# Accumulating x into the stored output: issued behind the chunk's own store, not one sample later

### What does this kernel compute?

```python
def _L0_conv_ref(x, ...):
    pooled = jnp.mean(x, axis=(2, 3))
    h = jax.nn.relu((pooled @ fc_w.T - abn_m) * (abn_g / jnp.sqrt(abn_v + EPS)) + abn_b)
    ch_att = jax.nn.sigmoid(h @ ch_w.T + ch_b)
    fl_att = jax.nn.sigmoid(h @ fl_w.T + fl_b)
    kn_att = jax.nn.softmax(h @ kn_w.T + kn_b, axis=1)
    agg_w = jnp.einsum('bk,koc->boc', kn_att, weight)
    y = jnp.einsum('bchw,boc->bohw', x * ch_att[:, :, None, None], agg_w)
    y = y * fl_att[:, :, None, None]
    inv = bn_g / jnp.sqrt(bn_v + EPS)
    return (y - bn_m[None, :, None, None]) * inv[None, :, None, None] + bn_b[None, :, None, None]

x = x + _L0_conv_ref(_gn(x), ...)      # _gn: group norm, 32 groups
```

### What was edited?

The wait of GpSimd for the evacuation of the second sample's chunk is taken out, so an accumulation is issued as soon as the store of its own chunk is complete. Nothing else is changed.

```diff
             def residual(s):
 
                 cols = slice(s * COLS, (s + 1) * COLS)
-                pool.wait_ge(evac_done, BANKS + CT * (CHUNKS + s + 1))
                 pool.wait_ge(chunk_out[s], 16)
                 pool.dma_start(out_d[0, :, :, cols], x_d[0, :, :, cols], accum_op=ALU.add).then_inc(residual_in, 16)
```

### What did one profiled run look like?

How to read it: one execution, slowest core, us unless ns; L and a number is a source line. 1 busy time by engine, 2 the same in 40 slices (tenths; PEclk the granted TensorE clock), 3 DMA queues, 4 the chain that set the end, 5 groups by cost and what they waited for, 6 DMA issues and landing times.

```text
span 2099.0 us, 33089 instructions
## 1 busy us (share of the span) xinstructions
PE 2054.8 (98%) x10848; PEld 1061.3 (51%) x10848; DVE 1897.1 (90%) x3063; ACT 1726.2 (82%) x2307; POOL 11.2 (1%) x20
## 2 busy tenths in 40 slices
PE   4999999999999999999999999999999999999999
PEld 2544455555555555555555555555555555555554
DVE  8888999999999999999999999999999999999974
ACT  5878788888888888888888888888888888888885
POOL 0000000000000000000000000000000000000000
PEclk9999999999999999999999999999999999999999
DMA  9679656566556565556655565665565655566522
GB/s 350 213 199 240 211 200 203 198 207 207 192 192 210 202 208 200 194 192 210 210 198 205 190 206 198 210 203 195 197 208 194 210 197 204 193 209 208 178 106 106
DMA packets 241612, 422.52 MB, mean 201 GB/s; under 512 B 7472, under 2 KB 240432, under 8 KB 241584
## 3 DMA queue, kind: packets, MB, share of 16 engines
q1 hardware_dynamic: 237888, 415.74, 58.1%
q0 software_dynamic: 3696, 6.42, 1.9%
HBM read 216.61 MB, written 211.94 MB: 204 GB/s over the span
## 4 chain that ended last, share of the span: by engine, by line
PE 92%; DMA 4%; DVE 3%; ACT 0%; SPq 0%; issue 0%; DVEq 0%
PE product L877 30%; PE product L876 30%; PE product L878 30%; DMA out<-x_ring 3%; DMA x_ring<-x 1%; DVE chunk_stats L465 1%; PE small L843 0%; PE product L898 0%; SPq L216 0%; PE product L899 0%; DVE x_ring L479 0%; PE product L891 0%; DVE x_lo L473 0%; DVE mixed_weight L602 0%; DVE w_lo L614 0%
## 5 line engine op out<-in xcount | busy, mean ns | idle before, releaser
L876 PE MATMUL product<-x_hi,w_hi 128*128 128x448 f16 x3552 | 1252.9, 353 | 3.6 <-DVE x_lo L473 2.2
L877 PE MATMUL product<-x_lo,w_hi 128*128 128x448 f16 x3552 | 1252.8, 353 | 0.0
L878 PE MATMUL product<-x_hi,w_lo 128*128 128x448 f16 x3552 | 1252.8, 353 | 0.0
L307 ACT ACTIVATE y<-product,out_bias,out_scale 128x448 f32<-128x448 f32 x892 | 638.5, 716 | 254.6 <-PE product L878 251.1
L286 ACT ACTIVATE x_norm<-x_ring,norm_bias,norm_scale 128x448 f32<-128x448 f32 x892 | 668.1, 750 | 0.0
L479 DVE TENSOR_TENSOR x_ring<-x_ring,y 128x896 f32<-128x896 f32 x432 | 463.3, 1084 | 80.2 <-ACT y L307 75.9
L876 PEld LDWEIGHTS product<-x_hi,w_hi 128*128 128x128 f16 x3552 | 350.4, 99 | 329.5 <-issue 8.9
L465 DVE BATCH_NORM_STATS2 chunk_stats<-x_ring 128x6 f32<-128x448 f32 x896 | 492.2, 613 | 22.9 <-DMA x_ring<-x 20.8
L878 PEld LDWEIGHTS product<-x_hi,w_lo 128*128 128x128 f16 x3552 | 347.8, 98 | 323.8 <-issue 0.9
L877 PEld LDWEIGHTS product<-x_lo,w_hi 128*128 128x128 f16 x3552 | 347.8, 98 | 321.1 <-issue 2.7
L473 DVE TENSOR_TENSOR x_lo<-x_norm,x_hi 128x1792 f16<-128x1792 f32 x222 | 447.5, 2016 | 14.6 <-ACT x_hi L295 14.5
(11 more groups left out here) (93 smaller groups left out, 328.0 us busy)
## 6 DMA issues: line engine op xcount, KB each, us to landing
x_ring<-x SPq DMA_DIRECT2D x224, 896.0 KB, 4.8
out<-x_ring SPq DMA_DIRECT2D x216, 896.0 KB, 3.8
out<-y SPq DMA_DIRECT2D x7, 896.0 KB, 4.7
out<-x POOLq DMA_DIRECT2D x7, 896.0 KB, 10.3
weight<-wt SPq DMA_DIRECT2D x8, 512.0 KB, 12.9
out<-x_ring SPq DMA_DIRECT2D x4, 224.0 KB, 1.9
params<-par SPq DMA_DIRECT2D x1, 462.0 KB, 12.1
```

The lines of the kernel that those rows point to most:

```text
L307: nc.scalar.activation(y[:, s % 2, t], acc[k % BANKS][:, 0:COLS], ACT.Identity, bias=obias[:, t:t + 1], scale=oscale[:, u, t:t + 1]).then_ ...
L876: nc.tensor.matmul(bank, whi[:, u, t, cols], hi, start=(t == 0), stop=False)
L877: nc.tensor.matmul(bank, whi[:, u, t, cols], lo, start=False, stop=False)
L878: ins = nc.tensor.matmul(bank, wlo[:, u, t, cols], hi, start=False, stop=(t == CT - 1))
```

### What were the times without the change?

| | |
|---|---|
| profiled execution, its time | 2100.75 us |
| its span | 2099.0 us |
| TensorE busy | 2054.8 us (98%) |
| VectorE busy | 1897.1 us (90%) |
| ScalarE busy | 1726.2 us (82%) |
| hardware DMA queue | 415.74 MB, 58.1% of 16 engines' span |
| software DMA queue (the accumulations) | 6.42 MB, 1.9% of 16 engines' span |
| accumulation, issue to landing (median) | 10.3 us |
| store of `y`, issue to landing (median) | 4.7 us |
| DMA busy, first five of 40 slices, in tenths | 9 6 7 9 6 |

### Did it help?

New time over old: 0.9931, so faster.

The kernel after the change took 2088.95 us (median of 4 runs, 2088.51 to 2091.26); the kernel before, run beside it, 2103.6 us (2101.17 to 2105.85). The ratio is 0.9931 with a 95% interval of 0.9919 to 0.9943: faster by 14.65 us, or 0.7%. The profiled executions took 2100.75 us before and 2088.51 us after, with spans of 2099.0 and 2086.7 us: the traces explain a difference of 12.3 us. The rest lies in the scatter of the kernel before, whose executions reach from 2101.16 to 2107.52 us over all comparisons; none of its longer executions has a trace, so what they lose more is not shown.

What follows compares the result with a forecast made beforehand. TensorE was taken to set the end. Waits of 4.2, 1.7 and 3.1 us plus 3.5 us of clock made 12.5 us; most back, 1 to 3 us lost: 2101.7 - 10.7 = 2091 us, range 2087 to 2099.

Steps and rivals of the forecast that it cites:

- the crowd behind the first sample: Right behind the first sample, seven accumulations beside each chunk's store and reload keep DMA 0.95 busy; TensorE loses 12.5 us.
- the early stretch: About 62 to 125 us, where accumulations move: DMA room for 33 of 40 us; evacuation waits only for stores over about 11 us.
- a rest of the accumulations: Accumulations left over beside the store at 117.65 us were to lose 1 to 3 us of the gain.
- the clock costs 25 x 0.14 = 3.5 us: In the stretch with TensorE's 4.2 us wait, the granted clock of 0.86 was to cost 3.5 us.
- the slow store at 117.65 us: Its slot's reload starts only at 127.53; VectorE's statistics wait 6.5 us, so TensorE waits 4.2 us for pooled sums.
- the three waits: TensorE idle 4.2 us behind the store at 117.65, later 1.7 and 3.1 us behind late loads, all on the path.

### Why the prediction held, and which of its terms did not

**The main cause.** Stores and reloads of the ring go through one queue, which waits for a slot's store to land before it issues that slot's reload and the next store. With one accumulation per chunk behind the first sample, a store took 8.3 to 13.3 us in place of 3.8 us (median in the steady state), and a turn of the queue 9.9 to 13.7 us, over the 9.1 us that TensorE needs for a chunk. So the queue fell behind turn by turn, VectorE got its chunks late for the statistics, and TensorE waited for what VectorE forms: the pooled sums, or the float16 rest. The change put the accumulations beside the first sample, where no reload waits for a store. Shown by: leaving them out altogether takes 2088.57 us, as long as the changed kernel (2088.95 us); issuing all seven one per chunk four samples later brings the old time back (2102.36 us); issuing them one per sample in the middle of a sample takes 2088.61 us, and one per sample beside its first chunk 2097.57 us. These runs show that place and spacing of the accumulations make the loss. That it passes through the one queue is read from the times of its issues; no run gave stores and reloads a queue each, which would test it outright.

The falling behind can be seen in the trace before the change itself, in the stores of the queue:

```profile
127.95 0.60 SPq L261 DMA_DIRECT2D out<-x_ring  x1
...
140.16 0.37 SPq L261 DMA_DIRECT2D out<-x_ring  x1
...
150.79 0.37 SPq L261 DMA_DIRECT2D out<-x_ring  x1
...
160.65 0.51 SPq L261 DMA_DIRECT2D out<-x_ring  x1
...
172.73 0.83 SPq L261 DMA_DIRECT2D out<-x_ring  x1
...
186.45 0.51 SPq L261 DMA_DIRECT2D out<-x_ring  x1
...
194.78 0.39 SPq L261 DMA_DIRECT2D out<-x_ring  x1
```

The first five turns take 58.5 us together, 11.7 us each; the sixth, with only the end of the last accumulation (issued at 177.32 us) beside it, 8.3 us.

Point by point:

- *That the crowd behind the first sample costs TensorE 12.5 us, all of it on the path.* It held: the spans differ by 12.3 us, and TensorE is busy for the whole of 125 to 150 and 175 to 225 us after the change.
- *That the early stretch has room, since a store of the first sample may take about 11 us.* It held, narrowly. These stores took 9.2 us in the median and 12.4 us at most; ScalarE waited 1.7 us for two of them, TensorE did not wait. There was some luck in it: the price of 9.4 to 9.9 us for a store in the crowd rests on rows that hold one store, of 9.9 us, while the stores issued at 160.65 and 172.73 us in the same crowd took 11.6 and 13.3 us, which is over the 11 us.
- *That 1 to 3 us would be lost to a rest of the accumulations beside the store at 117.65 us.* This step failed. The last accumulation is issued at 118.93 us, but the store at 117.61 us landed within 5.0 us, the statistics waited 1.0 us, and TensorE did not wait. Before the change the store at 117.65 us, with an accumulation issued 2.0 us ahead of it, took 9.9 us; that the order of the two decides is likely, but no run varies it alone. This step is most of the reason why the forecast of 2091 us lay above 2088.95 us.
- *That the clock costs 25 x 0.14 = 3.5 us.* Mis-sized: it cost 2.6 us. The mean of 0.86 counts time at half clock in which TensorE was idle anyway: from 142 to 143 us the clock read 0.50 and TensorE did nothing. Evacuations were 4.2 us late behind the wait and 6.86 us late once the clock was back.
- *That the slow store at 117.65 us explains the 4.2 us wait.* The smaller part of it. With a single accumulation beside a sample's first store TensorE waited 1.6 us at most and 1.1 us on average (seven of them made the kernel 9 us longer); the rest came from the second accumulation, beside the reload, which landed in 8.31 us in place of 5.91.
- *That the three waits are terms of their own.* They are not. With the first accumulation taken out of the crowd and the other six left in it, the time fell only from 2102.36 to 2097.5 us: the queue, not held up by the first stall, fell further behind, and its trace shows one wait of 8.0 us at the end. As the traces read, what adds up is the lag of the queue, and where it comes out depends on which reload has the nearest deadline. The forecast's total came out (12.5 us against 12.3) although its three terms are not independent.

On the way in which it works: the Trainium skill, "DMA: Bandwidth & Descriptors", section "Queues, rings and completion order", says that each DMA engine takes turns, packet by packet, between the queues that have work for it. The traces agree with that as far as they go: a store lands in 3.8 us when the queue is on time and no accumulation runs, and in 8.3 to 13.3 us beside accumulations of the same 896 KB on the other queue. Which of the two slows the other inside an engine, no run here shows.

### What carries over to other kernels?

A background transfer (here an accumulating one; a plain copy was not tried) that overlaps a ring of store, landing and reload is priced by what it does to one turn of that ring, against the time that the compute engine needs for a turn. With one accumulation behind every second chunk, once the queue was late, a turn took 11.7 us with an accumulation and 8.3 us without, against 9.1 us per chunk, so that such a pair still lost 1.9 us. Mean DMA shares hide that: in that run they read 0.83 to 0.87 from 370 to 445 us, and the time was still 2099.64 us against 2088.57 us without accumulations. Put such transfers where nothing waits for the ring, or so far apart that the queue catches up, and away from the load with the nearest deadline.

### What did the runs show of the hardware?

TensorE's clock fell to its lower level (1.2 GHz, a granted clock of 0.50) in waits of 4.2, 5.5 and 8.0 us and not in those of 1.6 and 2.6 us (clock 1.00). The stretches of 2 us around the end of the first wait of the kernel before, in the same columns as the stretches above, show it:

```profile
143.00:145.00 2.00, 1.24 (x5) 0.79 (x6) 1.97 (x4) 1.37 (x3) 0.00 (x0) 0.50 1.01 365
145.00:147.00 2.00, 2.00 (x7) 0.84 (x6) 1.94 (x4) 0.00 (x0) 0.00 (x0) 0.50 1.01 391
147.00:149.00 2.00, 2.00 (x8) 0.81 (x6) 1.82 (x6) 0.08 (x1) 0.00 (x0) 0.54 0.20 72
149.00:151.00 2.00, 2.00 (x12) 1.02 (x11) 1.37 (x3) 1.97 (x3) 1.07 (x1) 1.00 0.63 131
```

An accumulation of 896 KB took 10.3 us in the median from issue to landing with one per chunk beside the ring, 9.2 us with one in the middle of each sample, and 12.5 us beside the first sample; a plain load of the same size took 4.8 us in the steady state and a store 3.8 us.
